# Cross-attention, linear attention, MLP and expert block on eight cores: a bias term after the first transposes, a probe sum in PSUM, a tanh and a cast in two parts

## The chip, the cores and the metric

The kernel runs on all 8 cores of one Trainium2 chip. Each core takes 4 of the 32 batches (256 tokens of 512 features) and the whole set of weights; the cores exchange nothing. The metric is the device time of the slowest core, in microseconds (us), as the median of several executions.

## What is computed

The reference applies three residual blocks to x (32 x 64 x 512), with a second input ctx (32 x 512 x 256). `ln` is layer normalisation, with gain and shift where the names g and beta stand.

```
x = x + softmax((ln(x) Wq + bq)(ctx Wk + bk)^T) (ctx Wv + bv)          # cross attention

h = ln(x);  Q, K, V = ln(h W + b) * g + beta  for q, k, v;  a zero row in front of K and V
pQ = tanh(Q Wfq + bfq) + 1 ;  pK = tanh(K Wfk + bfk) + 1               # 16 heads of 32
probe = mean of Q over tokens / sqrt(32);  score = softmax(probe . K)  # per batch and head
KV = (pK * score)^T V ;  out = pQ KV / (pQ . sum(pK * score) + 1e-6)
a = ln(out) ;  x = x + h + a + gelu(a W1 + b1) W2 + b2

y = ln(x);  gates = 8 rounds of a Sinkhorn normalisation of y gate_w   # 8 experts
each expert takes its best tokens; their products, times the gate, are added to x
```

## The kernel before

**Tiles.** A core's 256 tokens are two tiles (t = 0, 1) of 128 tokens, two batches of 64 each. A matrix product in float32 precision is made of three products of rounded parts: each operand is split into a high part (a cast to fp32r) and a low part (what the cast left), and high x high, high x low and low x high are summed in PSUM. The weights come in units of 128 x 1024 values (512 KB) on SP's queue into `stage`; the high part of a unit is a cast by ScalarE (L568; of the very first unit, U_XQ, by VectorE, L812), the low part a subtraction by GpSimd or VectorE (L415) that waits for the cast. Both go to `ring`, which TensorE reads. PSUM is one tensor, `banks`, of 8 banks of 512 values.

**Order.** Nothing is scheduled by a program: each engine's instructions stand in the order in which the code writes them, and semaphores join them. So an instruction that waits holds back all that stand behind it on its engine. What matters here:

- TensorE, cross attention: query and key products (L1172), the key-bias term of tile 0 (`by_key_bias`, L1254, two columns), the scores of both tiles (L1267), the key-bias term of tile 1, then `probs_transposes(0)`, `probs_context(0)` and so on. VectorE adds the sum of a tile's bias term to the row maximum (L827 to L833), which ScalarE's exponential (L601) waits for.
- TensorE, linear attention: projections of Q, K, V (L1194), transposes (L1147) of the normalised Q and K, `probe_logits` (L1328), the features of K and Q (`key_features`, `query_features`), `keys_by_values` (L1360), `by_queries` (L1372). `by_queries(0, 1)`, the second half of tile 0, stands inside the twelve products of `key_features(1)`, behind the third of them. Four products on zeros (`keep_clock(4, 6)`) stand ahead of `keys_by_values(1)`.
- VectorE, linear attention: `probes(t)` sums the transposed Q of tile t over the tokens of a batch (L904, into the SBUF tensor `probe`), and multiplies the sums by a mask into `pm` (L908). Behind `probes(0)` stand the centring and scaling of Q of tile 1 (L782, L788). `weighted_keys(t)` multiplies a small row (L938), waits for ScalarE's tanh (L654, one instruction of 512 columns) and forms (tanh + 1) x score (L943, also one), for which `keys_by_values(t)` waits. On VectorE `weighted_keys(1)` stands behind `attended(0)`, which needs `by_queries(0, 1)`.
- GpSimd: the low parts of many units, and between them the powers of -1/2 of the variances (L486), in written order; that of the first tile of x1 stands behind the low part of unit 4.

Of the kernel before, what the change touches and what calls it, by code (L numbers as in the profile page):

```python
# [12 lines left out]
P = 128  # L13
# [103 lines left out]
def in_stage(u):  # L117
    return stage_slot(SPLIT.index(u))
# [7 lines left out]
def build(nc, d, out):  # L126
# [11 lines left out]
    with ctx:  # L138
        def sb(name, shape, dt=fp32):
            return ctx.enter_context(nc.sbuf_tensor(name, shape, dt))  # L140
# [77 lines left out]
        abias = sb("abias", [P, T])  # L218
        lsum = sb("lsum", [P, T])
        rl = sb("rl", [P, T])  # L220
        probe = sb("probe", [P, DC, BC])
        pm = sb("pm", [P, T, DC, DH])
        phi0 = sb("phi0", [P, DC])
        zero_key = sb("zero_key", [P, DC, HC])
# [25 lines left out]
        def half(u, w):  # L250

            if u in BORROWED:
                return (qT, kT)[u - U_EXP][:, w].rearrange("p c q -> p (c q)")
            return ring[:, slot_of(u), w, :]
# [13 lines left out]
        GATE_BANK = 0  # L268
        RAW_BANK = 1
        S0_BANKS = (5, 1)  # L270
        s0_of = [banks[:, b, 2:3] for b in S0_BANKS]
        XQ_BANKS, XK_BANKS = (0, 1, 6, 7), slice(2, 4)
        Q_BANKS, K_BANKS, V_BANKS = (0, 4), (1, 5), (6, 2)
# [19 lines left out]
        def bank(k):  # L293
            return banks[:, k, :]
# [7 lines left out]
        def bc(ap, n, shape):  # L302
            return ap.unsqueeze(n).broadcast_to(shape)
# [70 lines left out]
        def wait_high(eng, u):  # L374

            if u == U_XQ:
                eng.wait_ge(first_high, 1)
            else:
                eng.wait_ge(hi_split, len(split_upto(u)) - 1)

# [177 lines left out]
        def _(act):  # L558
            done = [0]

            def highs(upto):

                upto = split_upto(min(upto, U_GATHERED - 1))[1:]
                for u in upto[done[0]:]:
                    wait_unit(act, u)
                    if freed_by(u) >= 0:
                        act.wait_ge(unit_mm, finished(freed_by(u)))
                    act.copy(half(u, 0), stage[:, in_stage(u), :]).then_inc(hi_split, 1)  # L568
                done[0] = max(done[0], len(upto))
# [8 lines left out]
            def norm_high(n, t):  # L578
                high_halves(xT, t, XT_BANKS[n][t], xT_mm, XT_NTH[n] * T + t + 1, xT_hi)

            norm_high("x", 0)
            norm_high("x", 1)
            highs(1)
            act.wait_ge(in_cols, 16)
            act.copy(bk_pair[:, :, 0], col["x_bk"]).then_inc(vec_high, 1)
# [65 lines left out]

            def key_features(t):
                wait_tile(act, "fk", t)
                act.activation(pk[:, t, :], bank(FK_BANKS[t]), ACT.Tanh).then_inc(tanh_k, 1)  # L654

            def query_features(u):

# [87 lines left out]
        def _(dve):  # L745
            count = [0]

            def edge(ins):

                ins.then_inc(dve_chain, 1)  # L750
                count[0] += 1
                return count[0]
# [56 lines left out]
            for t in range(T):  # L809
                norm("x", t, xn[:, t, :], res[:, t, :])  # L810
            wait_unit(dve, U_XQ)
            dve.tensor_copy(half(U_XQ, 0), stage[:, in_stage(U_XQ), :]).then_inc(first_high, 1)  # L812
            norm_low("x", 0)
            norm_low("x", 1)
            lows(2)
# [83 lines left out]

            def probes(t):  # L900

                pairs = slice(t * BPT, (t + 1) * BPT)
                dve.wait_ge(QT_mm, t + 1)
                v = edge(dve.tensor_reduce(probe[:, :, pairs], bank(QT_BANKS[t]).rearrange("p (c b q) -> p c b q", c=DC, b=BPT),  # L904
                                           AX, ALU.add))
                dve.wait_ge(zeroed, 1)
                after(v)
                dve.tensor_tensor(pm[:, t, :, t * BPT * HC:(t + 1) * BPT * HC].rearrange("p c (b h) -> p c b h", b=BPT),  # L908
                                  bc(probe[:, :, pairs], 3, [P, DC, BPT, HC]),
                                  c["probe_mask"].unsqueeze(1).unsqueeze(1).broadcast_to([P, DC, BPT, HC]), ALU.mult)\  # L910
                    .then_inc(pm_ready, 1)

# [20 lines left out]
            def weighted_keys(t):  # L933

                score, by_batch = scores_of(t)
                dve.wait_ge(ex_mm, t + 1)
                after(zk_done)
                s0_done = edge(dve.tensor_tensor(  # L938
                    s0kv[:, t * BPT:(t + 1) * BPT], bc(by_batch.rearrange("p (b c) -> p b c", b=BPT), 3, [P, BPT, DC, HC]),
                    zero_key[:, :, :].unsqueeze(1).broadcast_to([P, BPT, DC, HC]), ALU.mult))  # L940
                dve.wait_ge(tanh_k, t + 1)
                by_head = pk[:, t, :].rearrange("p (h e) -> p h e", h=H)
                dve.scalar_tensor_tensor(by_head, by_head, 1.0, bc(score, 2, [P, H, DH]), ALU.add, ALU.mult).then_inc(pk_ready, 1)  # L943
                return s0_done

            def blocks(t, s0_done):
# [190 lines left out]
        def _(pe):  # L1137
# [112 lines left out]
            def by_key_bias(t):  # L1250

                for k in range(DC):
                    for l in range(2):
                        ins = pe.matmul(bank(S0_BANKS[t])[:, 0:2], qT[:, l, k, tile_cols(t)], bk_pair[:, k, :],  # L1254
                                        start=(k == 0 and l == 0), stop=(k == DC - 1 and l == 1))
                ins.then_inc(s0_mm, 1)
# [6 lines left out]
            for t in range(T):  # L1263
# [3 lines left out]
                        ins = pe.matmul(bank(6 + t)[bt * NQ:(bt + 1) * NQ, :], aT[:, k, b * NQ:(b + 1) * NQ], ctxT[:, k, b, :],  # L1267
                                        start=(k == 0), stop=(k == CC - 1))
                ins.then_inc(sc_mm, 1)
            by_key_bias(1)  # L1270

            def probs_transposes(t):
                pe.wait_ge(probs_ready, t + 1)
                transposes(2 + t, lambda k: probs[:, t, k * P:(k + 1) * P], KC).then_inc(pT_mm, 1)

            def probs_context(t, chunks=range(KC)):
                pe.wait_ge(in_ctx[t], 16)
                pe.wait_ge(pT_ready, t + 1)
                for k in chunks:
                    for bt in range(BPT):  # L1280
                        ins = pe.matmul(bank(t)[bt * NQ:(bt + 1) * NQ, 0:KD], pT[:, t, k, bt * NQ:(bt + 1) * NQ],
                                        ctxs[:, t * BPT + bt, k, :], start=(k == 0), stop=(k == KC - 1))
                if k == KC - 1:
                    ins.then_inc(pv_mm, 1)
# [9 lines left out]


            probs_transposes(0)
            probs_context(0)
            probs_transposes(1)
            add_bias(bank(4), "x_bv", first=False)
# [51 lines left out]
            def keys_by_values(t):  # L1351
                pe.wait_ge(ones_set, 1)
                pe.wait_ge(norm_ready["v"], t + 1)
                pe.wait_ge(pk_ready, t + 1)
                if t == 1:
                    pe.wait_ge(pq_ready, 2)

                for k in range(DC):
                    for bt in range(BPT):
                        ins = pe.matmul(bank(KV_PAIRS[t][bt] + k // 2)[:, (k % 2) * KVW:(k % 2 + 1) * KVW],  # L1360
                                        pk[bt * NQ:(bt + 1) * NQ, t, k * P:(k + 1) * P], sv[bt * NQ:(bt + 1) * NQ, t, k, :],
                                        start=True, stop=True)
                ins.then_inc(kv_mm, 1)
# [44 lines left out]
            query_features(1)  # L1408
            by_queries(0, 0)
            token_scores(1)  # L1410
            key_features(1, within=lambda k: by_queries(0, 1) if k == 2 else None)
            keep_clock(4, 6)
            keys_by_values(1)
            x_transposes("o", 0, on)
# [248 lines left out]
```

## Time and profile before

| | us |
|---|---|
| three timed executions | 168.35, 168.39, 169.43 (median 168.39) |
| the profiled execution, device time | 169.22 |
| its span, slowest core (core 7) | 167.1 |
| spans of all cores | 164.8 to 167.1 |
| outside the span (169.22 - 167.1) | 2.1 |
| TensorE busy | 156.0 (93%) |
| VectorE busy | 106.7 (64%) |
| ScalarE busy | 68.1 (41%) |
| GpSimd busy | 60.5 (36%) |

The profile is that of one execution, read on its slowest core unless another is named. Times count from the start of the span. TensorE is busy nearly always, so what counts are its few waits. A row of the timeline gives start, duration, engine, line, operation, output<-inputs, sizes, count, and, in brackets, how long the engine had been idle and what ended that.

### The profile page before, as it was taken

What the parts mean: (1) busy time and instruction counts of PE and PEld (TensorE: products, weight loads), DVE (VectorE), ACT (ScalarE), POOL (GpSimd) and SP (SyncE); (2) the same over time, 40 slices, a digit from 0 to 9 for tenths busy, and PEclk for the clock granted to TensorE, in tenths of its full rate; (3) what the DMA queues carried; (4) which work ended last, traced back from release to release, by engine and by line L of the source; (5) the groups of instructions that cost most, each with busy time, mean ns of one, the idle gap of its engine ahead of it and who ended that gap; (6) DMA issues with size and microseconds to landing.
All of it is one profiled execution on the core that took longest, in us unless ns stands there. A gap on an engine that the chain in (4) does not pass through costs nothing.

```text
span 167.1 us, 2736 instructions; the slowest of 8 cores (164.8 to 167.1 us)
## 1 busy us (share of the span) xinstructions
PE 156.0 (93%) x1034; PEld 123.9 (74%) x1034; DVE 106.7 (64%) x242; ACT 68.1 (41%) x128; POOL 60.5 (36%) x48
## 2 busy tenths in 40 slices
PE   7979898979999899997999999999999999999992
PEld 2559836648886689874889988998988878777371
DVE  1645234358799999847476865689764556656932
ACT  3225246662543662841907865386512013000130
POOL 1357047297397574946291251450001010000000
PEclk9999999999999999999999999999999999999998
DMA  4999999999999998070440348499998000000003
GB/s 144 194 319 285 344 336 325 347 329 311 303 396 311 342 311 294 39 213 38 129 125 18 119 169 221 154 246 276 274 341 326 1 4 0 0 0 0 4 0 126
DMA packets 8955, 32.23 MB, mean 193 GB/s; under 512 B 1128, under 2 KB 1640, under 8 KB 8560
## 3 DMA queue, kind: packets, MB, share of 16 engines
q1 hardware_dynamic: 8944, 32.07, 60.7%
q8 instruction: 8, 0.13, 0.3%
q14 instruction: 3, 0.02, 0.0%
HBM read 31.54 MB, written 0.52 MB: 192 GB/s over the span
## 4 chain that ended last, share of the span: by engine, by line
PE 66%; DMA 15%; DVE 6%; POOL 4%; issue 3%; ACT 3%; SPq 1%; DVEq 0%; ACTq 0%
PE banks L1194 31%; DMA stage<-in_weights 13%; PE banks L1172 12%; PE banks L1385 7%; PE banks L1147 4%; POOL ring L415 3%; PE banks L1541 2%; DMA res<-in_x 2%; DVE bn_all L767 2%; PE banks L1372 1%; PE banks L1360 1%; PE banks L1562 1%; ACT ring L568 1%; PE banks L1454 1%; PE banks L1527 1%
## 5 line engine op out<-in xcount | busy, mean ns | idle before, releaser
L415 POOL TENSOR_TENSOR ring<-stage,ring 128x1024 fp32r<-128x1024 f32 x18 | 43.7, 2431 | 30.4 <-ACT ring L568 27.2
L568 ACT CAST ring<-stage 128x1024 fp32r<-128x1024 f32 x30 | 30.9, 1058 | 7.1 <-DMA stage<-in_weights 7.1
L1194 PE MATMUL banks<-ring,xT 128*128 128x512 f32 x120 | 31.0, 401 | 0.0
L1194 PEld LDWEIGHTS banks<-ring,xT 128*128 128x128 f32 x120 | 21.6, 188 | 4.4 <-issue 0.3
L1194 PE MATMUL banks<-ring,gT 128*128 128x512 f32 x96 | 23.5, 394 | 0.0
L1172 PEld LDWEIGHTS banks<-xT,ring 128*128 128x128 f32 x168 | 20.9, 191 | 2.5 <-DVE ring L812 1.8
L1172 PE MATMUL banks<-xT,ring 128*128 128x256 f32 x168 | 21.7, 285 | 1.1 <-DVE ring L812 1.0
L1194 PEld LDWEIGHTS banks<-ring,gT 128*128 128x128 f32 x96 | 17.5, 188 | 3.3
L415 DVE TENSOR_TENSOR ring<-stage,ring 128x1024 fp32r<-128x1024 f32 x13 | 16.9, 1322 | 2.4 <-ACT ring L568 2.4
L575 ACT CAST xT<-banks 128x256 fp32r<-128x256 f32 x16 | 5.2, 385 | 16.2 <-PE banks L1147 16.1
L712 ACT ACTIVATE area<-banks,cols 128x256 f32<-128x256 f32 x16 | 6.7, 470 | 11.8 <-PE banks L1172 10.8
L1172 PE MATMUL banks<-qT,ring 128*128 128x256 f32 x72 | 9.5, 286 | 0.2 <-POOL ring L415 0.2
L1172 PEld LDWEIGHTS banks<-qT,ring 128*128 128x128 f32 x72 | 8.9, 191 | 0.6 <-POOL ring L415 0.4
L795 DVE TENSOR_TENSOR xT<-banks,xT 128x256 fp32r<-128x256 f32 x16 | 5.9, 417 | 4.4 <-ACT xT L575 4.3
L486 POOL TENSOR_TENSOR rstd_y<-mv_y,minus_half 128x1 f32<-128x1 f32 x2 | 1.1, 548 | 19.9 <-DVE mv_y L768 19.9
L1030 DVE CAST gT<-area 128x512 fp32r<-128x512 f32 x8 | 4.2, 528 | 5.9 <-ACT area L712 5.9
L767 DVE BATCH_NORM_STATS2 bn_all<-banks 128x6 f32<-128x512 f32 x9 | 6.2, 693 | 1.5 <-PE banks L1194 1.5
L737 ACT COPY area<-banks 128x320 f32<-128x320 f32 x2 | 0.9, 426 | 14.4 <-PE banks L1527 14.4
L1194 PE MATMUL banks<-ring,kT 128*128 128x512 f32 x24 | 6.1, 397 | 0.0
L1143 PE MATMUL banks<-idle 128*128 128x512 bf16 x12 | 4.6, 548 | 1.2 <-DVE idle L802 1.2
L1031 DVE TENSOR_TENSOR gT<-area,gT 128x512 fp32r<-128x512 f32 x8 | 5.5, 693 | 0.3
L1147 PE MATMUL banks<-cst,area 128*128 128x128 f32 x32 | 5.0, 279 | 0.7 <-DVE area L788 0.7
(197 smaller groups left out, 246.5 us busy)
## 6 DMA issues: line engine op xcount, KB each, us to landing
stage<-in_weights SPq DMA_DIRECT2D x38, 512.0 KB, 12.6
area<-in_ctxT SPq DMA_DIRECT2D x1, 2048.0 KB, 16.9
area<-in_ctx SPq DMA_DIRECT2D x2, 1024.0 KB, 19.8
rows<-in_rows SPq DMA_DIRECT2D x4, 512.0 KB, 19.9
rows<-in_weights SPq DMA_DIRECT2D x4, 512.0 KB, 9.8
area<-in_weights SPq DMA_DIRECT2D x2, 512.0 KB, 13.3
res<-in_x SPq DMA_DIRECT2D x2, 256.0 KB, 3.4
probs<-in_weights SPq DMA_DIRECT2D x1, 512.0 KB, 14.6
```

The source lines that it names most:

```text
L415: return eng.tensor_tensor(half(u, 1), stage[:, in_stage(u), :], half(u, 0).bitcast(fp32), ALU.subtract)
L568: act.copy(half(u, 0), stage[:, in_stage(u), :]).then_inc(hi_split, 1)
L575: act.copy(dst[:, 0, 2 * i:2 * i + 2, tile_cols(t)], split(bank(bk), DC)[:, 2 * i:2 * i + 2, :])\
L712: ins = act.activation(g32[:, u % 2, o, :], bank(H1_BANKS[u % 4])[:, o * TOK:(o + 1) * TOK], ACT.Gelu, bias=b1c[:, f:f + 1])
L767: after(edge(dve.bn_stats(bn[n][:, t, 0:6], ap)))
L795: dve.tensor_tensor(dst[:, 1, 2 * i:2 * i + 2, tile_cols(t)], split(bank(bk), DC)[:, 2 * i:2 * i + 2, :], dst[:, 0, 2 * i:2 * i + 2, tile_ ...
L1031: dve.tensor_tensor(gT[:, u % G_SLOTS, 1], g32[:, u % 2], gT[:, u % G_SLOTS, 0].bitcast(fp32), ALU.subtract)\
L1143: pe.matmul(bank(bk), idle[:, 0:P], idle[:, :], start=True, stop=True)
L1147: ins = pe.transpose(bank(bk)[:, k * P:(k + 1) * P], in_(k), ident)
L1172: ins = pe.matmul(outs[o], half(u, w)[:, at:at + P], x[:, l, k, :], start=(done[o] == 0), stop=(done[o] == len(PARTS) * DC - 1))
L1194: ins = pe.matmul(out_, x(l, k), half(u, w)[:, k * D:(k + 1) * D], start=(first and k == 0 and n == 0), stop=(last and k == 1 and n == len ...
L1385: ins = pe.matmul(bank(H1_BANKS[u])[:, o * TOK + t * P:o * TOK + (t + 1) * P], native(U_W1[u])[:, at:at + P], raw_T[:, t, k, :], start=(k ...
```

## The change

1. **Key-bias term of tile 1.** `by_key_bias(1)` moves on TensorE from behind the scores to behind `probs_transposes(0)`.
2. **Probe sums.** The sums of tile 0 go to eight columns of PSUM bank 3; those of tile 1 to an SBUF tensor of their own, without gaps.
3. **tanh by halves.** `key_features(t)` on ScalarE, and the product with the scores on VectorE, are two instructions of 256 columns each with a semaphore step each; `keys_by_values(t)` waits for the first half, and for the second after eight of its sixteen products.
4. **First cast by two engines.** VectorE casts columns 0 to 511 of the first unit, ScalarE columns 512 to 1023; who reads the high part waits for both.
5. **`by_queries(0, 1)`** stands behind the second product of `key_features(1)`, not the third.

```diff
-        probe = sb("probe", [P, DC, BC])
+        probe_1 = sb("probe_1", [P, DC * BPT])
+        probe_of = [(banks[:, 3, 0:DC * BPT], probe_1[:, :])[t].rearrange("p (c b) -> p c b", c=DC) for t in range(T)]
...
             if u == U_XQ:
-                eng.wait_ge(first_high, 1)
+                eng.wait_ge(first_high, 2)
...
             norm_high("x", 1)
+            wait_unit(act, U_XQ)
+            act.copy(half(U_XQ, 0)[:, UNIT // 2:UNIT], stage[:, in_stage(U_XQ), UNIT // 2:UNIT]).then_inc(first_high, 1)
             highs(1)
...
                 wait_tile(act, "fk", t)
-                act.activation(pk[:, t, :], bank(FK_BANKS[t]), ACT.Tanh).then_inc(tanh_k, 1)
+                for i in range(2):
+                    part = slice(i * D // 2, (i + 1) * D // 2)
+                    act.activation(pk[:, t, part], bank(FK_BANKS[t])[:, part], ACT.Tanh).then_inc(tanh_k, 1)
...
             wait_unit(dve, U_XQ)
-            dve.tensor_copy(half(U_XQ, 0), stage[:, in_stage(U_XQ), :]).then_inc(first_high, 1)
+            dve.tensor_copy(half(U_XQ, 0)[:, 0:UNIT // 2], stage[:, in_stage(U_XQ), 0:UNIT // 2]).then_inc(first_high, 1)
...
-                dve.wait_ge(tanh_k, t + 1)
-                by_head = pk[:, t, :].rearrange("p (h e) -> p h e", h=H)
-                dve.scalar_tensor_tensor(by_head, by_head, 1.0, bc(score, 2, [P, H, DH]), ALU.add, ALU.mult).then_inc(pk_ready, 1)
+                for i in range(2):
+                    heads = slice(i * H // 2, (i + 1) * H // 2)
+                    dve.wait_ge(tanh_k, 2 * t + i + 1)
+                    by_head = pk[:, t, :].rearrange("p (h e) -> p h e", h=H)[:, heads]
+                    dve.scalar_tensor_tensor(by_head, by_head, 1.0, bc(score[:, heads], 2, [P, H // 2, DH]), ALU.add, ALU.mult)\
+                        .then_inc(pk_ready, 1)
...
                 ins.then_inc(sc_mm, 1)
-            by_key_bias(1)
...
             probs_transposes(0)
+            by_key_bias(1)
             probs_context(0)
...
-                pe.wait_ge(pk_ready, t + 1)
...
                 for k in range(DC):
+                    if k % 2 == 0:
+                        pe.wait_ge(pk_ready, 2 * t + k // 2 + 1)
...
-            key_features(1, within=lambda k: by_queries(0, 1) if k == 2 else None)
+            key_features(1, within=lambda k: by_queries(0, 1) if k == 1 else None)
```

In `probes(t)` both uses of `probe[:, :, pairs]` become `probe_of[t]`. Line numbers of the changed kernel are 5 to 9 higher.

TensorE in the cross attention, before (L1254 the key-bias term, L1267 the scores, L1147 transposes, L1281 `probs_context(0)`):

```order
L1254 MATMUL banks<-bk_pair,qT 128x2 x8
L1267 MATMUL banks<-area,aT 64x512 x8
L1254 MATMUL banks<-bk_pair,qT 128x2 x8
L1147 MATMUL banks<-cst,probs 128x128 x4
L1281 MATMUL banks<-area,pT 64x256 x8
```

The same place of the change:

```order
L1262 MATMUL banks<-bk_pair,qT 128x2 x8
L1275 MATMUL banks<-area,aT 64x512 x8
L1155 MATMUL banks<-cst,probs 128x128 x4
L1262 MATMUL banks<-bk_pair,qT 128x2 x8
L1288 MATMUL banks<-area,pT 64x256 x8
```

The second key-bias term has changed places with the four transposes of tile 0's probabilities.

TensorE from the bias row of `key_features(1)` to `keys_by_values(1)`, before (L1194 `key_features(1)`, L1372 `by_queries(0, 1)`, L1143 products on zeros, L1360 `keys_by_values(1)`):

```order
L1183 MATMUL banks<-bias,quad_of 128x512
L1194 MATMUL banks<-ring,kT 128x512 x3
L1372 MATMUL banks<-area 64x132 x4
L1194 MATMUL banks<-ring,kT 128x512 x9
L1143 MATMUL banks<-idle 128x512 x4
L1360 MATMUL banks<-area 128x132 x8
```

The same place of the change:

```order
L1191 MATMUL banks<-bias,quad_of 128x512
L1202 MATMUL banks<-ring,kT 128x512 x2
L1381 MATMUL banks<-area 64x132 x4
L1202 MATMUL banks<-ring,kT 128x512 x10
L1151 MATMUL banks<-idle 128x512 x4
L1369 MATMUL banks<-area 128x132 x8
```

One product of `key_features(1)` has gone from ahead of `by_queries(0, 1)` to behind it; the rest stands as it was.

VectorE from the centring of tile 0's output to `blocks(1)`, before (L782 `attended_centre(0)`, L938 and L943 `weighted_keys(1)`, L788 `attended_scale(0)`, L956 `blocks(1)`):

```order
L782 SCALAR_TENSOR_TENSOR banks<-banks,mv_o,rows 128x512
L938 TENSOR_TENSOR area<-banks,zero_key 128x32
L943 SCALAR_TENSOR_TENSOR area<-area,banks 128x512
L788 SCALAR_TENSOR_TENSOR area<-banks,rstd_o,rows 128x512
L956 TENSOR_TENSOR banks<-banks,area 128x2x2x4
```

The same place of the change:

```order
L787 SCALAR_TENSOR_TENSOR banks<-banks,mv_o,rows 128x512
L943 TENSOR_TENSOR area<-banks,zero_key 128x32
L950 SCALAR_TENSOR_TENSOR area<-area,banks 128x256 x2
L793 SCALAR_TENSOR_TENSOR area<-banks,rstd_o,rows 128x512
L964 TENSOR_TENSOR banks<-banks,area 128x2x2x4
```

The product with the scores has become two of 256 columns; nothing else moved.

## Rows read from the trace of the kernel before

**Rows 1.** Cores view: span and mean granted clock of TensorE, two cores.

```profile
core 6: 166.0 us, clock 1.000
core 7: 167.1 us, clock 0.995
```

**Rows 2.** Timeline of core 7, linear attention up to `keys_by_values(0)`.

```profile
36.21 0.66 PE L1147 MATMUL banks<-cst,xn 128*128 128x128 f32 x4 [0.86 <-DVE xn L772]
...
50.73 2.41 POOL L415 TENSOR_TENSOR ring<-stage,ring 128x1024 fp32r<-128x1024 f32 x1
50.89 2.29 DVE L908 TENSOR_TENSOR pm<-probe,cst 128x32 f32<-128x32 f32 x1
...
54.69 0.66 PE L1147 MATMUL banks<-cst,area 128*128 128x128 f32 x4 [0.67 <-DVE area L788]
...
65.70 1.17 PE L1360 MATMUL banks<-area 64*128 64x132 f32 x16
```

**Rows 3.** Timeline of core 6, the same stretch.

```profile
36.13 0.66 PE L1147 MATMUL banks<-cst,xn 128*128 128x128 f32 x4 [1.09 <-DVE xn L772]
...
50.79 0.19 DVE L908 TENSOR_TENSOR pm<-probe,cst 128x32 f32<-128x32 f32 x1
...
51.19 2.40 POOL L415 TENSOR_TENSOR ring<-stage,ring 128x1024 fp32r<-128x1024 f32 x1
...
64.58 1.17 PE L1360 MATMUL banks<-area 64*128 64x132 f32 x16
```

**Rows 4.** Timeline of core 7, `blocks(0)` to `keys_by_values(1)`.

```profile
69.55 0.17 DVE L957 TENSOR_TENSOR area<-banks,cst 128x16 f32<-128x16 f32 x1
...
70.43 0.67 PE L1372 MATMUL banks<-area 128*64 128x132 f32 x8
...
71.38 0.60 ACT L665 ACTIVATE area<-banks 128x512 f32<-128x512 f32 x1
...
75.59 0.60 ACT L654 ACTIVATE area<-banks 128x512 f32<-128x512 f32 x1 [2.68 <-PE banks L1194]
...
75.65 0.76 DVE L782 SCALAR_TENSOR_TENSOR banks<-banks,mv_o,rows 128x512 f32<-128x512 f32 x1
76.14 2.35 POOL L415 TENSOR_TENSOR ring<-stage,ring 128x1024 fp32r<-128x1024 f32 x1
76.32 0.18 DVE L938 TENSOR_TENSOR area<-banks,zero_key 128x32 f32<-128x32 f32 x1
76.42 0.68 DVE L943 SCALAR_TENSOR_TENSOR area<-area,banks 128x512 f32<-128x512 f32 x1
...
77.35 1.17 PE L1360 MATMUL banks<-area 64*128 64x132 f32 x16 [0.92 <-DVE area L943]
...
81.45 0.76 DVE L795 TENSOR_TENSOR xT<-banks,xT 128x256 fp32r<-128x256 f32 x2
```

**Rows 5.** Chain that ended last, core 7: start, us, what.

```profile
71.97 0.70 PE banks L1194 x3
```

**Rows 6.** Timeline of core 7, cross attention up to x1's first transposes.

```profile
9.02 0.69 DVE L812 CAST ring<-stage 128x1024 fp32r<-128x1024 f32 x1 [1.80 <-DMA stage<-in_weights]
...
20.96 3.65 PE L1267 MATMUL banks<-area,aT 128*64 128x512 f32 x16 [0.50 <-DMA area<-in_ctxT]
...
24.55 1.05 PE L1254 MATMUL banks<-bk_pair,qT 128*128 128x2 f32 x8
...
31.27 1.05 ACT L568 CAST ring<-stage 128x1024 fp32r<-128x1024 f32 x1 [0.95 <-DMA stage<-in_weights]
...
32.40 2.38 POOL L415 TENSOR_TENSOR ring<-stage,ring 128x1024 fp32r<-128x1024 f32 x1 [4.04 <-ACT ring L568]
...
33.62 0.20 DVE L768 BATCH_NORM_AGGREGATE mv_x<-bn_all 128x2 f32<-128x9 f32 x1
...
34.73 0.58 POOL L486 TENSOR_TENSOR rstd_x<-mv_x,minus_half 128x1 f32<-128x1 f32 x1
```

**Rows 7.** Windows view, core 7: stretch, us, PE busy (count), clock, DMA share, GB/s.

```profile
100.00:150.00 50.00, 50.00 (x289) 1.00 0.52 156
```

More of the change, by code:

```diff
@@ L900, in probes @@
             def probes(t):
-                pairs = slice(t * BPT, (t + 1) * BPT)
+                probe = probe_of[t]
                 dve.wait_ge(QT_mm, t + 1)
-                v = edge(dve.tensor_reduce(probe[:, :, pairs], bank(QT_BANKS[t]).rearrange("p (c b q) -> p c b q", c=DC, b=BPT),
+                v = edge(dve.tensor_reduce(probe, bank(QT_BANKS[t]).rearrange("p (c b q) -> p c b q", c=DC, b=BPT),
                                            AX, ALU.add))
@@ L908, in probes @@
                 dve.tensor_tensor(pm[:, t, :, t * BPT * HC:(t + 1) * BPT * HC].rearrange("p c (b h) -> p c b h", b=BPT),
-                                  bc(probe[:, :, pairs], 3, [P, DC, BPT, HC]),
+                                  bc(probe, 3, [P, DC, BPT, HC]),
                                   c["probe_mask"].unsqueeze(1).unsqueeze(1).broadcast_to([P, DC, BPT, HC]), ALU.mult)\
```

## Prediction

> **What bounds the kernel now.** I read the cores view first. The slowest core, 7, has a span of 167.1 us; core 6 has 166.0 with the same program and the same work [rows 1]. A difference of 1.1 us between cores that compute the same is worth explaining before anything else. The windows view says that the last two thirds are TensorE's alone: from 100 to 150 us it is busy for 50.00 of 50 us at full clock [rows 7]. Whatever TensorE gains ahead of that stretch should therefore arrive at the end; the weights keep pace, since their share of DMA there is 0.52. So the question is which of TensorE's waits ahead of 100 us the edits shorten. The timeline names them, and they are three kinds.
>
> *The head, up to 36.21 us.* The transposes of x1 wait 0.86 us for VectorE [rows 2]. That wait hangs on a transfer: ScalarE had idled 0.95 us for the weights of unit 4 and cast them from 31.27, GpSimd formed the low part from 32.40 to 34.78, and only behind it, in written order, stands the power that the normalisation needs, from 34.73 [rows 6]. The variance had been ready at 33.62 + 0.20 = 33.82. So TensorE's work of tile 0 could end 0.9 us sooner or later without moving 36.21.
>
> *Tile 1's Q, at 54.69 us.* The transposes wait 0.67 us for VectorE, which is late for one reason: the mask product L908, 128 x 32 values, took 2.29 us. It started at 50.89, just behind a GpSimd subtraction (50.73 to 53.14), and ended at 53.18, when that did [rows 2]. On core 6 the same instruction started at 50.79, ahead of GpSimd's at 51.19, and took 0.19 [rows 3].
>
> *`keys_by_values(1)`, at 77.35 us.* TensorE waits 0.92 us for L943, after four products on zeros that are no work either [rows 4].
>
> **The change, part by part.**
>
> *Probe sums of tile 0 in PSUM.* The two cores price the stretch. From x1's transposes to `keys_by_values(0)` core 7 takes 65.70 - 36.21 = 29.49 us, core 6 64.58 - 36.13 = 28.45 [rows 2, 3]: 1.04. From the same start to the end of the span it is 130.89 against 129.87 [rows 1 to 3]: 1.02, so nothing is given back later. I take 1.03. That covers the 0.67 of wait and what the transposes, the logits and the pipeline lose around it. Whether the new form is held up too: the trace has no mask product with its input in PSUM, but L938 is one in all but name. It has 128 x 32 values, one input from PSUM, one from SBUF and its result to SBUF; it started 0.18 us into a GpSimd subtraction of 2.35 us (76.14) and took 0.18 [rows 4]. So L908 should take about 0.19 wherever GpSimd stands. Bounds: 0 (held up all the same) to 1.04; I take 1.03, by the row of the same shape.
>
> The Trainium skill, "SBUF — State Buffer", section "SBUF: two separate sides", says that VectorE and GpSimd share one pair of ports under an exclusive lock; an instruction of VectorE with two SBUF inputs waits for the whole of a GpSimd instruction that began first. This trace agrees (2.29 us against 0.19). The rule frees tile 0's product, and leaves tile 1's as it was, whose sums stay in SBUF; that is the third rival below.
>
> *`by_queries(0, 1)` one product sooner.* Three products of `key_features(1)` take 0.70 us [rows 5], one 0.23. The chain on VectorE that ends in L943 starts with `by_queries(0, 1)`, so it moves up by 0.23. The features that `by_queries(0, 1)` needs are ready at 71.38 + 0.60 = 71.98 [rows 4]; it would start at 71.97 + 0.70 - 0.23 = 72.44, so no new wait.
>
> *tanh and product by halves.* L943 ran from 76.42 to 77.10, and TensorE started 0.25 later. With the chain 0.23 sooner it starts at 76.19. A pair of 256 columns takes 0.76 (L795) where one of 512 takes 0.68 (L943), 0.08 more; 480 columns are worth 0.68 - 0.18 = 0.50 (L943 against L938), so 256 are worth 0.27 [rows 4]. The first half ends 0.76 - 0.27 - 0.08 = 0.41 after the start, at 76.60, and TensorE starts at 76.85 instead of 77.35: 0.50 sooner, the 0.23 included. The second half ends at 76.95 and is seen at 77.20; TensorE wants it after half of 1.17 us, at 77.43. The tanh is in time: in one piece it ran from 75.59 to 76.19, so its first half is there by 76.0 and its second, with 0.1 more for the extra instruction, by 76.3. Behind the halves VectorE scales tile 0's output, 0.76 us as L782, ready for TensorE at 76.95 + 0.76 + 0.25 = 77.96; TensorE arrives at 76.85 + 1.1 = 77.95. That is even, with nothing to spare. Bounds: 0.23 (halves bring nothing) to 0.55; I take 0.50. In tile 0 the extra 0.08 on VectorE lies under `query_features(0)`.
>
> *Key-bias term of tile 1.* The transposes of tile 0's probabilities get ahead of 1.05 us of products (24.55, rows 6), tile 1's exponential gets later by the transposes' time, about 0.7 (0.66 for four of them at 36.21, rows 2). Either way the effect on tile 0 stays inside the 0.9 us that GpSimd and the transfer set. Cost and gain: 0. If that cover went (weights sooner), the gain could be up to 0.9.
>
> *First cast.* VectorE's 0.69 us from 9.02 becomes half of it, ScalarE's half of 1.05 with its fixed part some 0.55 to 0.63 [rows 6]. TensorE starts 0.06 to 0.14 sooner, and loses it at 20.96, where the scores wait 0.50 for ctx [rows 6]. 0.
>
> **The sum.** 1.03 + 0.50 = 1.53. The profiled execution took 169.22: 167.69 after. Its slowest core was one with the stretched product. The timed runs are 168.35, 168.39 and 169.43; with the profiled one they form two pairs about 1 us apart, as if in two of four the slowest core had had early weights or had escaped the stretch. In the first case all 1.53 come off 168.39 (166.86), in the second 0.50 (167.89). I put the sum on the middle of the four, (168.39 + 169.22) / 2 = 168.8: **167.3 us**, 0.6% under the median of 168.39.
>
> **Rivals.**
>
> *Only the halves count (167.9).* The slowest core of most executions has no stretch, as core 6 has none, or L908 is held up in PSUM too. For it: core 6 was only 1.1 us behind. Against it: core 7, the slowest, had it. 168.39 - 0.50 = 167.9.
>
> *The head gives too (166.4).* If unit 4 lands sooner, GpSimd is free sooner, and TensorE's earlier transposes and cast show: up to 0.9 more, 167.3 - 0.9 = 166.4. Against it: ScalarE idled 0.95 us for just this transfer [rows 6].
>
> *The stall moves to tile 1 (169.3).* Its mask product still reads two SBUF tensors. If a GpSimd subtraction begins just ahead of it, VectorE loses 2.29 - 0.19 = 2.10 us. `by_queries(0, 0)` then waits: VectorE had `blocks(0)` ready at 69.55 + 0.17 = 69.72, TensorE came at 70.43 [rows 4], 0.71 of slack, so the price is 1.4. On a core without the stretch today it is 1.4 - 0.5 = 0.9 more than 168.39, 169.3; on one with it, 1.4 goes against 1.53 and nothing changes. It decides where GpSimd's subtraction starts in the 2.4 us ahead of the product, instead of ending before it. By the page named above this would happen whenever the two meet; no row here shows it.
>
> *The halves bring nothing* (a late tanh, or the scaling behind them late): 0.23 instead of 0.50, 167.6, inside the forecast's range.
>
> **How the numbers follow.** Forecast, both gains on the deciding core, 166.8 to 167.7: 0.66. Only the halves: 0.2. The head too: 0.08. The stall moved: 0.06. A range of 166.6 to 168.0 holds the forecast, the second case and its spread, and leaves out most of the last two. About 1% is what a measurement of this kernel can tell from no change; 1% under 168.39 is 166.7. The head's case lies beyond it and so does a good part of the forecast's (0.27 in all); slower by over 1% is above 170.1, which only a stall that meets a slow execution reaches (0.04); the rest, 0.69, is within 1%.
>
> **What would show it.** Right: L908 takes 0.2 us on every core and tile; no wait at the transposes of tile 1's Q; from x1's transposes to `keys_by_values(0)` 28.4 to 28.5 us on all cores; the wait at `keys_by_values(1)` about 0.4 instead of 0.92; x1's transposes at the same time as before; from them to the end 129.4. Wrong: a stretched product of tile 1, a wait ahead of `by_queries(0, 0)`, a wait of x1's transposes that shrinks because they start sooner, or a new wait in 100 to 150 us.

## The result, and the profile after

| | before | after |
|---|---|---|
| median of four timed executions each | 168.46 | 166.68 |
| all of them | 168.35, 168.39, 168.53, 169.43 | 166.35, 166.61, 166.75, 166.91 |
| profiled execution | 169.22 | 166.35 |
| spans of its cores | 164.8 to 167.1 | 162.4 to 164.2 |
| TensorE busy | 156.0 (93%) | 156.1 (95%) |

A fourth execution of before has joined the three that the prediction knew, so its median is 168.46. The medians lie 1.8 us (1.1%) apart; the measured ratio is 0.9883, 95% interval 0.9848 to 0.9919, that is 1.2% faster. The forecast was 167.3, a range of 166.6 to 168.0, and "within 1%" as the likeliest outcome. The median lies at the lower end of the range; the time that the ratio gives, 0.9883 x 168.46 = 166.5, lies just under it; and the gain is beyond 1%. So the change gained more than was forecast: 1.8 us instead of 1.1.

The first thing to look at is the instruction on which two thirds of the sum rested. Timeline of the changed kernel, core 7 (start, us, engine, line, operation; L913 is what L908 was before):

```profile
48.91 2.41 POOL L416 TENSOR_TENSOR ring<-stage,ring 128x1024 fp32r<-128x1024 f32 x1
49.09 0.19 DVE L913 TENSOR_TENSOR pm<-banks,cst 128x32 f32<-128x32 f32 x1
...
52.05 0.60 PE L1155 MATMUL banks<-cst,area 128*128 128x128 f32 x4
```

GpSimd's subtraction began 0.18 us ahead of the mask product, much as on core 7 before (0.16, rows 2), and the product took 0.19 instead of 2.29. On all eight cores the subtraction began first, by 0.17 to 0.20, and the product took 0.19. TensorE's wait at the transposes of tile 1's Q (the last row) is gone. From x1's transposes to `keys_by_values(0)` every core takes 28.45 to 28.47, where core 7 took 29.49 and core 6 28.45 [rows 2, 3].

The second place is `keys_by_values(1)`, here on core 0:

```profile
73.04 1.04 PE L1151 MATMUL banks<-idle 128*128 128x512 bf16 x4
...
73.23 0.66 ACT L659 ACTIVATE area<-banks 128x256 f32<-128x256 f32 x2 [2.65 <-PE banks L1202]
...
73.85 0.74 DVE L950 SCALAR_TENSOR_TENSOR area<-area,banks 128x256 f32<-128x256 f32 x2
...
74.40 1.17 PE L1369 MATMUL banks<-area 64*128 64x132 f32 x16 [0.33 <-DVE area L950]
```

The pair of halves (L950) starts at 73.85 and the products start at 74.40, ahead of the pair's end at 74.59. The wait is 0.33 where it was 0.92 [rows 4]. The chain view of the same core cuts the 0.55 between them (start, us, what):

```profile
73.93 0.34 DVE area L950
74.27 0.14 issue
74.40 1.17 PE banks L1369 x16
```

The first half ended at 74.27 and TensorE began 0.13 later.

The view of what TensorE waits for names what is left on core 0 (us in total, times, longest):

```profile
PE banks L1151 <- DVE idle L807: 1.2, 1, 1.2
PE banks L1394 <- ACT xn L685: 1.0, 2, 0.6
PE banks L1155 <- DVE xn L777: 0.5, 1, 0.5
PE banks L1180 <- ACT ring L585: 0.5, 1, 0.5
PE banks L1369 <- DVE area L950: 0.3, 1, 0.3
PE banks L1180 <- POOL ring L416: 0.3, 1, 0.3
PE banks L1191 <- DVE bias L861: 0.3, 1, 0.3
```

The fourth is the first cast: TensorE now waits for ScalarE's half of it. The last is new, a wait of 0.3 for tile 1's bias: its exponential now comes a little later, and TensorE comes sooner. The third is x1's transposes, which I had expected on every core. It is there on cores 0 and 7 alone (0.51 and 0.42); before, all eight cores had it (0.31 to 1.09). That is one of the signs that the prediction named for being wrong. On the other cores nothing waits, as on core 1:

```profile
30.31 2.38 POOL L416 TENSOR_TENSOR ring<-stage,ring 128x1024 fp32r<-128x1024 f32 x1 [4.63 <-ACT ring L569]
...
32.48 0.20 DVE L773 BATCH_NORM_AGGREGATE mv_x<-bn_all 128x2 f32<-128x9 f32 x1
...
32.76 0.57 POOL L487 TENSOR_TENSOR rstd_x<-mv_x,minus_half 128x1 f32<-128x1 f32 x1
...
34.22 0.66 PE L1155 MATMUL banks<-cst,xn 128*128 128x128 f32 x4
```

Here unit 4's low part ends at 32.69, as the variance gets ready at 32.68. On core 0 it ends at 33.47, 0.6 behind its variance; in [rows 6] it was 0.96.

### The profile page after: what moved, and what is told of

The parts are those of the page before. It is cut to its first block, busy times and chain, and to the rows that moved or that the text cites. A ratio compares the mean times of both kernels' runs of the same rounds, so it can differ in the third digit from the quotient of the medians.

```text
span 164.2 us, 2741 instructions; the slowest of 8 cores (162.4 to 164.2 us)
## 1 busy us (share of the span) xinstructions
PE 156.1 (95%) x1034; PEld 124.0 (76%) x1034; DVE 105.4 (64%) x244; ACT 69.2 (42%) x131; POOL 60.6 (37%) x48
## 4 chain that ended last, share of the span: by engine, by line
PE 78%; DMA 12%; DVE 2%; POOL 2%; ACT 2%; issue 1%; SPq 1%; DVEq 0%; ACTq 0%
PE banks L1202 37%; PE banks L1180 12%; DMA stage<-in_weights 12%; PE banks L1394 7%; PE banks L1155 4%; PE banks L1151 2%; PE banks L1550 2%; POOL ring L416 1%; PE banks L1381 1%; PE banks L1369 1%; PE banks L1571 1%; PE banks L1463 1%; PE banks L1536 1%; PE banks L1244 1%; PE banks L1191 1%
## 5 line engine op out<-in xcount | busy, mean ns | idle before, releaser
L416 DVE TENSOR_TENSOR ring<-stage,ring 128x1024 fp32r<-128x1024 f32 x13 | 17.7, 1379 | 1.8 <-ACT ring L569 1.8
L1191 PE MATMUL banks<-bias,quad_of 128*128 128x512 f32 x12 | 5.3, 461 | 0.3 <-DVE bias L861 0.3
```

What stands on the lines that cost most here:

```text
L416: return eng.tensor_tensor(half(u, 1), stage[:, in_stage(u), :], half(u, 0).bitcast(fp32), ALU.subtract)
L1191: pe.matmul(out_, quad_of[:, q, :], bias[:, at:at + D], start=first, stop=False)
```

## The experiments

**How they are read.** Most chips used here lowered TensorE's granted clock on some cores, so only part of the runs gives a ratio. Three distances in the trace can be read on the cores at full clock, and on most of them they repeat to 0.03 us: from the first scores to tile 0's attended values (A), from x1's transposes to `keys_by_values(0)` (B), and from there to `keys_by_values(1)` (C). Before they are 10.24, 29.50 (28.45 on cores 2 and 6) and 11.65; after 9.93, 28.46 and 11.03. Beside them stands the median span of all cores of all executions of a kernel whose granted clock was 0.994 or more. It tells what a typical core gains, and not what the slowest one does, which sets the time.

| kernel | ratio to before (95%) | A | B | C | span at full clock (cores), before's beside it |
|---|---|---|---|---|---|
| changed, `all_again` | 0.9909 (0.9854, 0.9964) | 9.93 | 28.48 | 11.03 | 163.9 (27), 165.4 (35) |
| changed, `all_third` | none | 9.93 | 28.46 | 11.03 | 163.8 (30), 165.5 (39) |
| `probe_only_again` | 0.9973 (0.9929, 1.0017) | 10.24 | 28.46 | 11.65 | 164.55 (22), 165.4 (35) |
| `b_all_but_psum` | 0.9944 (0.9905, 0.9983) | 9.93 | 29.50 | 11.03 | 164.7 (75), 165.4 (160) |
| `b_keybias_only` | none | 9.93 | 29.50 | 11.65 | 165.1 (49), 165.4 (160) |
| `keybias_again` | none | 9.92 | 29.50 | 11.65 | 165.2 (30), 165.5 (39) |
| `e_all_but_keybias` | none | 10.24 | 28.47 | 11.03 | 163.85 (36), 165.5 (39) |
| `b_cast_only` | 0.9987 (0.9962, 1.0012) | 10.24 (10.46 and 10.57 on cores 6 and 7) | 29.50 | 11.65 | 165.5 (102), 165.4 (160) |
| `c_all_power_first` | 0.9907 (0.9876, 0.9939) | 9.93 | 29.48 (29.26 on core 6) | 11.03 | 164.55 (42), 165.4 (160) |
| `d_all_byq0` | 0.9912 (0.9876, 0.9947) | 9.93 | 28.47 | 10.85 | 163.6 (25), 165.4 (35) |
| `d_spoil_sbuf` | none | 9.93 (10.25 on core 2) | 28.46 | 11.03 | 163.45 (12), 165.4 (35) |

Rows beside the same number of cores of before shared their chip. The 35 cores leave out one execution of before that took 530.53 us. Standard errors of the spans are about 0.05 to 0.15 us. The longer A on single cores comes with a late transfer: on core 6 of `b_cast_only` TensorE waits 0.29 for ctx.

**The parts alone, first attempt.** The changed kernel, and before with one part each:

`a_probe_only` has the sums in PSUM, with the reduction and the mask product on them:

```diff
-        probe = sb("probe", [P, DC, BC])
+        probe_1 = sb("probe_1", [P, DC * BPT])
+        probe_of = [(banks[:, 3, 0:DC * BPT], probe_1[:, :])[t].rearrange("p (c b) -> p c b", c=DC) for t in range(T)]
```

`a_halves_only` has the tanh and L943 in two halves each, and:

```diff
-            key_features(1, within=lambda k: by_queries(0, 1) if k == 2 else None)
+            key_features(1, within=lambda k: by_queries(0, 1) if k == 1 else None)
```

`a_head_only` has the first cast by two engines, and:

```diff
-            by_key_bias(1)
...
             probs_transposes(0)
+            by_key_bias(1)
```

> The changed kernel once more, beside single parts of it on the same chip. Theory (three gains that add up: probe sums 1.0 us, halves with the earlier by_queries 0.6, head 0.2): 1.7 to 1.9 us under the kernel before; from x1's first transposes to the end of the span 129.3 us on every core. Rival (the 1.8 us measured are 1.6 of these two and the rest is that transfers came early in those executions): 1.5 to 1.6 us under it.

> The kernel before with the probe sums alone changed. Theory (the slowest core is nearly always one with the stretched mask product): 0.9 to 1.05 us faster, L908's counterpart 0.19 us on all cores, 28.45 us from x1's first transposes to keys_by_values(0) on all cores. Rival (in half of the executions the slowest core has no stretch): 0 to 0.5 us faster.

> The kernel before with tanh and product by halves and by_queries(0, 1) one product sooner. Theory: 11.03 us from keys_by_values(0) to keys_by_values(1) on all cores instead of 11.65, and 0.5 to 0.65 us faster. Rival (the gain there is given back behind it, in the waits for the copies): 0.3 us or less.

> The kernel before with the key-bias term moved and the first cast by two engines. Theory (the head of the slowest core is set by the weights of unit 4 in part of the executions, by the engines in the others): 0.1 to 0.3 us faster; 9.92 us from the scores to tile 0's attended values instead of 10.24. Forecast's view (unit 4 sets it always): 0.

Measured: 171.16, 173.18, 173.14 and 171.93 against 173.51; none is precise enough for a ratio. This chip granted every core less than full clock, though TensorE had work. Windows of `a_halves_only`, core 7 (stretch, us, busy time and count of PE, PEld, DVE, ACT and POOL, clock, DMA share, GB/s):

```profile
18.00:32.00 14.00, 13.23 (x79) 8.20 (x78) 4.22 (x14) 7.06 (x13) 4.70 (x5) 0.81 1.00 325
...
48.00:62.00 14.00, 14.00 (x74) 11.42 (x73) 13.48 (x29) 8.03 (x18) 9.93 (x8) 0.81 1.00 336
```

At such a clock TensorE is slow enough to hide the mask product: B was 29.8 (cores 0 to 3) and 30.4 (cores 4 to 7) with the stretched product (2.22 to 2.25 us) and without it (0.19). So the probe part can't be priced here. C could be: 11.03 with the halves and 11.65 without, on every core to 0.03. Two kernels left the sums in SBUF, `a_halves_only` and `a_head_only`; both had the stretched product on all eight cores. That is the first sign against my reading that some executions escape it.

**Everything but PSUM.** The changed kernel with tile 0's sums back in SBUF:

```diff
+        probe_0 = sb("probe_0", [P, DC * BPT])
...
-        probe_of = [(banks[:, 3, 0:DC * BPT], probe_1[:, :])[t].rearrange("p (c b) -> p c b", c=DC) for t in range(T)]
+        probe_of = [(probe_0[:, :], probe_1[:, :])[t].rearrange("p (c b) -> p c b", c=DC) for t in range(T)]
```

> The changed kernel with tile 0's probe sums back in an SBUF tensor of their own. Theory (the mask product is held up by GpSimd when both its inputs are in SBUF, and that costs the slowest core 1.0 us): 0.7 to 0.9 us faster than the kernel before, and on the cores with a product of 2.3 us 29.5 us from x1's first transposes to keys_by_values(0) where the clock is full. Rival (the stretch seldom decides): 1.5 us or more faster.

Measured: the row in the table. Core 7 of it:

```profile
49.92 2.42 POOL L417 TENSOR_TENSOR ring<-stage,ring 128x1024 fp32r<-128x1024 f32 x1
50.12 2.28 DVE L914 TENSOR_TENSOR pm<-probe,cst 128x32 f32<-128x32 f32 x1
```

All eight cores show 2.26 to 2.30. With the place of the sums as the only difference from the changed kernel, B is 29.50 instead of 28.46, and the span falls by 0.7 from before (165.4 to 164.7) instead of by 1.5 to 1.7. The other way round, `probe_only_again` takes before and moves the sums alone:

> The kernel before with the probe sums alone changed, on a chip at full clock if there is one. Theory: 28.45 us from x1's first transposes to keys_by_values(0) on all cores at full clock, 0.9 to 1.05 us faster. Rival (the slowest core often has no stretch in the kernel before): 0.3 to 0.7 us faster.

It gives 164.55 against 165.4. So the move to PSUM is worth 1.03 in B and 0.8 to 1.0 in the span. The interval of its ratio holds 1. Cores 4 to 7 ran at a lower clock and took 29.6 to 29.8 for B; at such a clock the first set had shown no gain.

**The changed kernel once more**, on that chip:

> The changed kernel once more, beside its parts, on a chip at full clock if there is one. Theory (1.03 us of mask product, 0.62 of halves, 0.1 to 0.3 of the key-bias term): a ratio of 0.989 to 0.990, 1.7 to 1.9 us. Rival (the first measurement had early transfers by chance): 0.990 to 0.992, 1.4 to 1.65 us.

The three distances are those of the first comparison, but the gain is smaller: 1.5 us per core at full clock and a ratio of 0.9909. Those are the numbers of the rival, by which transfers came early in the first comparison. The spans say the same: the median core of the changed kernel took 163.5 there, and 163.9 and 163.8 in the two later sets. The intervals of the two ratios overlap, so this is not settled.

**The key-bias product.** My forecast set it at zero. Three kernels ask: before with this move alone, twice, and the changed kernel without it (`e_all_but_keybias`), beside the changed kernel.

> The kernel before with the key-bias term of tile 1 moved, nothing else. Theory (this is the head's gain): 9.92 us instead of 10.24 from the scores to tile 0's attended values, 0.1 to 0.3 us faster. Forecast's view: the 0.3 us are lost to the wait for unit 4, 0.

> Before with the key-bias product moved alone; its first whole time fell to disturbed cores. Theory that the head reaches the end: 0.2 to 0.3 us less than before, ratio 0.998 to 0.999. Theory of my forecast: 1.000. The interval from scores to attended values 9.93 in either; what tells them apart is the start of x1's first transposes (0.3 earlier or not) and the whole time.

> The changed kernel with tile 1's key-bias product back behind its own scores. If moving it is worth what stage intervals showed (9.93 against 10.24 us from the scores to tile 0's attended values), this kernel shows 10.23 on every core there, TensorE's x1 transposes 0.3 us later on the cores where unit 4's transfer is not late, and a time 0.1 to 0.3 us above the changed kernel's. If my forecast of zero holds at the end of the span (unit 4's transfer covers it), the interval is 10.23 too, but x1's first transposes start at the same time as in the changed kernel and the times agree within 0.1. Ratio to before expected 0.990 to 0.992.

> The changed kernel beside it on the same chip. Expected: ratio 0.989 (0.985 to 0.992) as in the first comparison, intervals 9.93, 28.46 and 11.03 on cores at full clock.

`b_keybias_only` took 181.89 with two cores at a clock of 0.87, so it has no ratio either. At full clock A is 9.92 to 9.93 on most cores where the product is moved and 10.24 where not, so TensorE does gain 0.31. The span: alone 0.3 less on both chips (165.1 against 165.4, 165.2 against 165.5, standard errors 0.1), but 163.8 against 163.85 with the rest of the change in place. The whole times of this set (171.03 changed, 169.95 without the move, 170.97 with it alone, 171.88 before) spread over several us with the clock of cores 4 to 7 and price nothing. What decides is the start of x1's transposes. Core 1 of the two kernels, first without the move:

```profile
19.87 3.65 PE L1275 MATMUL banks<-area,aT 128*64 128x512 f32 x16
...
23.46 1.05 PE L1262 MATMUL banks<-bk_pair,qT 128*128 128x2 f32 x8
24.37 0.66 PE L1155 MATMUL banks<-cst,probs 128*128 128x128 f32 x4
...
25.79 1.95 PE L1289 MATMUL banks<-area,pT 128*64 128x256 f32 x16 [0.77 <-ACT pT L609]
...
30.11 1.65 PE L1202 MATMUL banks<-ring,oT 128*128 128x512 f32 x6
...
34.27 0.66 PE L1155 MATMUL banks<-cst,xn 128*128 128x128 f32 x4
```

and with it (`all_third`):

```profile
19.07 3.65 PE L1275 MATMUL banks<-area,aT 128*64 128x512 f32 x16
...
22.86 0.65 PE L1155 MATMUL banks<-cst,probs 128*128 128x128 f32 x4
23.27 1.03 PE L1262 MATMUL banks<-bk_pair,qT 128*128 128x2 f32 x8
...
24.28 1.95 PE L1288 MATMUL banks<-area,pT 128*64 128x256 f32 x16
...
27.10 0.50 PE L1191 MATMUL banks<-bias,quad_of 128*128 128x512 f32 x1 [0.28 <-DVE bias L861]
...
29.00 1.65 PE L1202 MATMUL banks<-ring,oT 128*128 128x512 f32 x6
...
33.17 0.66 PE L1155 MATMUL banks<-cst,xn 128*128 128x128 f32 x4
```

The rows show where the gain comes from. Without the move TensorE does the key-bias products, then the transposes of the probabilities, and then waits 0.77 for ScalarE's copy of them (pT). With it the key-bias products fill that wait. The kernel before has the same wait, on all eight cores; core 7:

```profile
26.89 1.95 PE L1281 MATMUL banks<-area,pT 128*64 128x256 f32 x16 [0.77 <-ACT pT L606]
```

Of the 0.77, 0.14 is lost ahead of the transposes (22.86 against 19.07 + 3.65 = 22.72) and 0.28 goes to the new wait for tile 1's bias. At the attended values 0.31 is left (29.00 - 19.07 = 9.93 against 30.11 - 19.87 = 10.24), which accounts for 0.73 of the 0.77. On this core x1's transposes wait for nothing in either, so the 0.31 arrives. In `all_third` five of eight cores waited there for VectorE (0.34 to 0.82), without the move two of eight. The move turns the gain into a wait on the cores where the transfer is late. So its worth lies between 0 and 0.3, by how the weights land, and no run here fixes it closer.

**The first cast.** Before with `U_XQ`'s high half by two engines:

```diff
-                eng.wait_ge(first_high, 1)
+                eng.wait_ge(first_high, 2)
...
+            wait_unit(act, U_XQ)
+            act.copy(half(U_XQ, 0)[:, UNIT // 2:UNIT], stage[:, in_stage(U_XQ), UNIT // 2:UNIT]).then_inc(first_high, 1)
...
-            dve.tensor_copy(half(U_XQ, 0), stage[:, in_stage(U_XQ), :]).then_inc(first_high, 1)
+            dve.tensor_copy(half(U_XQ, 0)[:, 0:UNIT // 2], stage[:, in_stage(U_XQ), 0:UNIT // 2]).then_inc(first_high, 1)
```

> The kernel before with the first cast by two engines, nothing else. Theory: nothing, -0.1 to +0.1 us. ScalarE is still busy with the halves of x's transposed tiles when the weights land, so its half ends at about the time at which VectorE's whole cast ended. Rival: 0.1 to 0.3 us faster, if the start of the first products reaches the scores.

Neither the ratio nor the span (165.5 against 165.4) shows a gain. The three distances start at the scores, behind the cast, and can't tell. Core 0 shows why (start, us, engine, line):

```profile
8.08 0.43 DVE L814 CAST ring<-stage 128x512 fp32r<-128x512 f32 x1 [0.40 <-DMA stage<-in_weights]
...
8.43 0.65 ACT L575 CAST xT<-banks 128x256 fp32r<-128x256 f32 x2 [0.34 <-PE banks L1149]
...
8.96 0.63 ACT L584 CAST ring<-stage 128x512 fp32r<-128x512 f32 x1
9.64 1.09 PE L1174 MATMUL banks<-xT,ring 128*128 128x256 f32 x7 [0.39 <-ACT ring L584]
```

VectorE's half is ready at 8.51, ScalarE's only at 9.59, since it stands behind ScalarE's casts of x. A whole cast by VectorE, 0.69 us [rows 6], would have ended at about 8.77 here, an estimate from these rows.

**GpSimd's power ahead of the weights.** If unit 4's low part holds x1's transposes up, the power can go first:

```diff
-            lows(4)
             rsqrt("x1", 0)
+            lows(4)
```

> The changed kernel with GpSimd's power for x1's tile 0 ahead of the low part of unit 4, not behind it. If late weights of unit 4 set the head of the slowest core in most executions: 0.3 to 0.8 us faster than the changed kernel, x1's first transposes 1.5 us behind the variance on every core. If the engines set it: the same start, and 0 to 0.6 us slower, since the low part of unit 4 comes later and GpSimd's next parts with it.

Measured: x1's first transposes wait on no core any more; they start 1.55 us behind the variance (1.77 on core 6). But B is 29.48 instead of 28.46, and the span 164.55, 0.85 under before instead of 1.5 to 1.7. On core 0 GpSimd then works through three units without a gap:

```profile
32.29 0.20 DVE L773 BATCH_NORM_AGGREGATE mv_x<-bn_all 128x2 f32<-128x9 f32 x1
32.57 0.57 POOL L487 TENSOR_TENSOR rstd_x<-mv_x,minus_half 128x1 f32<-128x1 f32 x1 [5.67 <-DVE mv_x L773]
33.10 7.13 POOL L416 TENSOR_TENSOR ring<-stage,ring 128x1024 fp32r<-128x1024 f32 x3
...
34.04 0.66 PE L1155 MATMUL banks<-cst,xn 128*128 128x128 f32 x4
...
37.60 0.20 DVE L773 BATCH_NORM_AGGREGATE mv_x<-bn_all 128x2 f32<-128x9 f32 x1
...
40.20 0.56 POOL L487 TENSOR_TENSOR rstd_x<-mv_x,minus_half 128x1 f32<-128x1 f32 x1
...
41.39 0.66 PE L1155 MATMUL banks<-cst,xn 128*128 128x128 f32 x4 [0.37 <-DVE xn L777]
```

It had idled 5.67 us for tile 0's variance and then owes three subtractions in a row. Tile 1's variance is ready at 37.80 and its power starts only at 40.20. Tile 1's transposes stand 7.35 us behind tile 0's; on core 0 of the changed kernel it is 6.43 (34.90 to 41.33). The wait has moved from tile 0 to tile 1, and a typical core loses about as much as PSUM had gained. The whole time doesn't show that loss: the ratio, 0.9907, is that of the changed kernel (0.9909). What it may gain on the slowest core, where unit 4 comes late, these six executions don't separate.

**The stretched product on tile 1, provoked.** My third rival, a stall of tile 1's mask product. In the changed kernel GpSimd gets one extra subtraction of 128x1024 just ahead of it, in SBUF alone; its result is overwritten later:

```diff
+            pool.wait_ge(in_late, 16)
+            pool.wait_ge(pk_ready, 2)
+            v = edge(pool.tensor_tensor(gT[:, 0].rearrange("p w f q -> p (w f q)"), cst[:, 0:UNIT], cst[:, 0:UNIT], ALU.subtract))
+            pool.wait_ge(pool_chain, v)
             rsqrt("v", 1)
```

> The changed kernel with one more GpSimd subtraction of 128x1024 values that nobody needs, started when tile 0's second product with the scores is done, so that it runs when tile 1's mask product comes, whose inputs are both in SBUF. Theory (the lock goes with two SBUF inputs): tile 1's mask product takes 1.5 to 2.4 us on every core and ends with the subtraction; TensorE waits for it ahead of the logits or ahead of by_queries(0, 0), and the span grows by 0.5 to 1.4 us at full clock. Rival (the stretch in tile 0 had another cause, its place or its layout): 0.19 us as before, span unchanged.

Core 1:

```profile
60.57 1.89 POOL L545 TENSOR_TENSOR gT<-cst 128x1024 fp32r<-128x1024 f32 x1 [0.96 <-DVE area L954]
61.13 1.38 DVE L917 TENSOR_TENSOR pm<-probe,cst 128x32 f32<-128x32 f32 x1
```

The product starts 0.56 into GpSimd's instruction and ends with it, on all eight cores: the mechanism stands. Place and layout are answered too: this is another instruction, and in `b_all_but_psum` the sums lay in a tensor without gaps and the product still took 2.28. The price did not stand: on the four cores at full clock B, C and the distance from x1's transposes to the end (129.25 to 129.30) are those of the changed kernel. VectorE's order shows where 1.19 us went, here in the changed kernel, core 1:

```profile
64.55 0.30 DVE L923 TENSOR_TENSOR banks<-banks,cst 128x128 f32<-128x128 f32 x1 [0.51 <-PE banks L1336]
...
66.34 0.17 DVE L965 TENSOR_TENSOR area<-banks,cst 128x16 f32<-128x16 f32 x1
...
67.40 0.67 PE L1381 MATMUL banks<-area 128*64 128x132 f32 x8
```

VectorE idles 0.51 ahead of L923, and `blocks(0)` is ready at 66.51, 0.89 ahead of TensorE. 0.51 + 0.89 = 1.40 covers 1.19. With the extra subtraction the same core has used up the first (its L927, the counterpart of L923, starts with no idle time ahead of it) and keeps 0.30 of the second (ready at 66.87, TensorE at 67.17). Of a whole stretched product of 2.10 more, an estimate from these rows is a price of 0.7.

**One product sooner still.**

```diff
-            key_features(1, within=lambda k: by_queries(0, 1) if k == 1 else None)
+            key_features(1, within=lambda k: by_queries(0, 1) if k == 0 else None)
```

> The changed kernel with by_queries(0, 1) behind the first product of key_features(1) instead of the second. The features it needs are ready at 69.65 us on core 0 of the changed kernel, and TensorE would be there at 69.87. Theory: 10.80 us from keys_by_values(0) to keys_by_values(1) instead of 11.03, and 0.1 to 0.25 us under the changed kernel. Rival (tanh, or the scaling behind the halves, is late next): the same time as the changed kernel.

C is 10.85 on all cores, 0.18 less (expected 10.80). TensorE has no wait of 0.2 or more left there (core 3):

```profile
72.85 1.04 PE L1151 MATMUL banks<-idle 128*128 128x512 bf16 x4
...
73.46 0.75 DVE L950 SCALAR_TENSOR_TENSOR area<-area,banks 128x256 f32<-128x256 f32 x2
...
74.03 1.17 PE L1369 MATMUL banks<-area 64*128 64x132 f32 x16
```

The products on zeros end at 73.89 (72.85 + 1.04), and the first half, which takes 0.41 to 0.42 of the pair's 0.75, ends at 73.88. So from here on the zeros bound TensorE as much as VectorE does. From x1's transposes to the end it is 129.2 against 129.3, and the whole time can't tell it from the changed kernel (0.9912 against 0.9909).

## Why the prediction came out as it did

**Probe sums in PSUM, 1.03: right.** 1.03 in B, and 0.8 to 1.0 in the span, with the sums' place as the only edit. The Trainium skill, "SBUF — State Buffer", section "SBUF: two separate sides", says that GpSimd and a VectorE instruction with two SBUF inputs take a shared pair of ports under an exclusive lock. These runs agree (2.28 against 0.19, and 1.38 where provoked).

**Halves and one product sooner, 0.50: mis-sized, 0.62.** The first half ends 0.42 behind its start, as forecast (0.41), and the pair starts where it should (73.85, or 10.48 behind `keys_by_values(0)`; forecast 76.19 - 65.70 = 10.49). The hand-over to TensorE I took as 0.25, from L943's end at 77.10 to 77.35; it measured 0.13, and that is the difference. The wait left is 0.33, forecast 0.4.

**First cast, 0: right in its size, not in its reason.** The prediction let TensorE start 0.06 to 0.14 sooner and lose it at the scores. ScalarE's half is late in the trace at hand, so TensorE starts no sooner there.

**Key-bias product, 0: only partly right.** "Either way the effect on tile 0 stays inside the 0.9 us that GpSimd and the transfer set" took one execution's late transfers for all: in that profile all eight cores wait at x1's transposes, in `b_cast_only`, which leaves this part as it was, four of eight. The list of TensorE's waits also left out the 0.77 for the copied probabilities, the one that this edit shortens. TensorE gains 0.31, and it reaches x1's transposes wherever unit 4 is in time (six of eight cores in the changed kernel's profile). In the span it was 0.3 alone and 0.05, inside the error, with the rest in place.

**The base: wrong.** Parts as measured are 1.03 + 0.62 = 1.65, plus 0 to 0.3; at full clock a core's span fell by 1.5 to 1.7, and the median by 1.8. The sum, 1.53, was close. The step that failed is "I put the sum on the middle of the four", 168.8, where the comparison is with the median: 168.8 - 1.53 = 167.3 lets only 1.1 of the 1.53 come off 168.39. I had read two pairs of times 1 us apart as executions with and without the stretched product, which also carried the rival "only the halves count". The profile at hand spoke against it: I had looked at core 7 and core 6, but six of its eight cores have the stretched product (2.27 to 2.29), and only cores 2 and 6 escape. The runs agree: in `b_all_but_psum`, `b_keybias_only`, `keybias_again`, `b_cast_only`, `a_halves_only` and `a_head_only` eight of eight cores had it, and sixteen of before's 22 times on the chip of `b_all_but_psum` lie between 167.6 and 169.3 with no gap (the others are 170.6 and above). So every profiled execution with the sums in SBUF has it on six cores or more, and the sum comes off the median: 168.39 - 1.53 = 166.86, and with the halves as measured 166.74. The measured median is 166.68. What the ratio shows beyond that, 166.5, stays open: the key-bias product and early transfers can each give a few tenths. The base is also what put the chance of a gain beyond 1% at 0.27: 166.86 lies 0.9% under the median, at the bound, where the two outcomes are about even.

**The rivals.** "Only the halves count" fell with the same runs: without the move to PSUM B stays at 29.50. "The head gives too" was right in kind, and at most 0.3 instead of 0.9. "The stall moves to tile 1": the place and the mechanism are real, it doesn't happen in the changed kernel, and its price was too high. I set VectorE's loss against one slack, TensorE's at `by_queries(0, 0)`, and left out the idle time of VectorE itself ahead of the logits.

## What to carry to other kernels

When two cores run the same program and differ by a microsecond, find the instruction that differs. It prices a stall better than a sum over waits (here 1.03 against a wait of 0.67), since the difference from a common start to the end of the span has every follow-on in it. Then count the cores that have the stall before splitting whole times into executions with and without it: here it is six of eight, so the slowest core is mostly one of them. And price a delay against all the idle time that it passes on the way, on its own engine as well as on the one that waits.

## What the runs showed of the hardware that was not expected

A VectorE product of 128 x 32 values with two inputs in SBUF ended with the GpSimd subtraction that had begun before it, to within 0.1 us: it took 2.28 us or 1.38 instead of 0.19. One input in PSUM was enough to take 0.19 in the same place, on 8 of 8 cores. Where VectorE began first, on cores 2 and 6 before, the product took 0.19 with both inputs in SBUF.

The same stall cost nothing in B at a lower granted clock, 0.81 from 48 to 62 us in `a_halves_only`. TensorE was busy for 14.00 of those 14 us.
